# Four-layer transformer kernel: placing matmuls as four 32-row tiles, masks and maxima as 64-row tiles, bias rows in bf16

## What was changed

Placing: the projections' columns are reordered (`spread`), and each placing matmul contracts over 32 rows in place of 128, four of them on the four row groups of the array, writing to four different banks. Their number stays at 48. They come in two halves, each with queries and keys, in place of four. The copies of a half are two of 512 columns on ScalarE and two on VectorE, in place of one of 1024 columns per quarter. Masks are added by four 64x64 matmuls in place of two of 128x128, and the local maxima by matmuls over 64 rows with a copy of the split maxima in each half of the partitions. A bias is one bf16 matmul over 24 rows that hold three bf16 parts, made once at the start. The turn tables of all four engines differ.

```diff
--- before.py
+++ after.py
...
+    halves = lambda a: np.tile(a.reshape(2, 64, -1).transpose(1, 0, 2), (2, 1, 1)).astype(bf16)
+    put("band_qk", halves(np.concatenate([band[0:128, 0:128], band[128:256, 64:256]], 1)))
+    put("band_kq", halves(np.concatenate([band.T[0:128, 0:192], band.T[128:256, 128:256]], 1)))
     caus = np.where(q[None, :128] <= q[:128, None], 0.0, far)
-    put("caus", np.concatenate([caus, caus.T], 1).astype(bf16))
+    put("caus", halves(np.concatenate([caus, caus.T], 1)))
...
-    sel, sel3 = np.zeros((P, 8, P), f32), np.zeros((P, 8, P), f32)
+    sel3 = np.zeros((P, 8, P), f32)
     for h in range(8):
-        sel[h, h] = 1.0
         sel3[h:24:8, h] = 1.0
-    put("sel", sel)
+        sel3[64 + h:88:8, h] = 1.0
...
+    place = np.zeros((4, 2, 2, 8, 2, 3, 2, P), f32)
     for side, kinds in enumerate((PARTS_Q, PARTS_K)):
         for c, part in enumerate(kinds):
-            for h in range(16):
-                for dd in range(8):
-                    place[h * 8 + dd, side, part, h // 2, 64 * (h % 2) + 8 * c + dd] = 1.0
-    put("place", place.reshape(P, 6, 8 * P).astype(bf16))
+            for half in range(2):
+                for hh in range(2):
+                    for dd in range(8):
+                        place[:, half, hh, dd, side, part, half, 64 * hh + 8 * c + dd] = 1.0
+    put("place", place.reshape(P, 6, 2 * P).astype(bf16))
...
+    gate = np.concatenate([i["L1_ffn_bg"].reshape(1, 8), np.zeros((7, 8), f32)])
+    three = np.tile(np.concatenate([np.stack(rows), gate], 1), (3, 1))
+    put("rows", np.concatenate([three, np.zeros((P - 24, DM + 8), f32)]))
...
+        def quarter(hh, half):
+
+            r = slice(64 * hh, 64 * hh + 64)
+            return r, slice(64 * half, 64 * half + 64), w["identb"][r, r]
+
         def row(name):
 
-            return w["sel"][:, ROWS.index(name), :], w["rows"][:]
+            return w["sel3"][:, ROWS.index(name), :], rows3[:, 0:DM]
 
 
         def stats_vector(dve, step, src):
...
-            return [(8 + n, "place", n) for n in range(4)] \
+            return [(8 + 2 * n, "place", n) for n in range(2)] \
...
+        def placed(s, side, high):
+
+            return psum[s][:].rearrange("p (g n) -> p g n", g=4)[:, 2 * high:2 * high + 2, side * SEQ:(side + 1) * SEQ]
+
+        def placed_to(s, side, half, high):
+
+            at = half * 1024 + high * 512
+            return att_buf(s)[side][:, at:at + 512].rearrange("p (g n) -> p g n", g=2)
...
-                    side, half = divmod(n, 2)
-                    rows_ = slice(half * 1024, (half + 1) * 1024)
-                    if stage == "place" and half == 0 and side == 0:
+                    if stage == "place":
                         act.wait_ge(*sig("proj_ready", s).next(act))
-                        act.activation(att_buf(s)[0][:, rows_], psum[s][:, rows_], ACT.Identity)\
-                           .then_inc(*sig("q_copied", s).up())
-                    elif stage == "place" and half == 0:
-                        act.wait_ge(*sig("proj_ready", s).next(act))
-                        act.activation(att_buf(s)[1][:, rows_], psum[s][:, rows_], ACT.Identity,
-                                       bias=w["ones_rows"][:, 0:1]).then_inc(*sig("k_copied", s).up())
+                        act.activation(placed_to(s, 0, n, 0), placed(s, 0, 0), ACT.Identity)
+                        act.activation(placed_to(s, 1, n, 0), placed(s, 1, 0), ACT.Identity,
+                                       bias=w["ones_rows"][:, 0:1]).then_inc(*sig("q_copied", s).up())
                     elif stage == "unit":
                         act.wait_ge(*sig("st_ready", s).next(act))
...
-            def place(s, side, half):
+            def place(s, half):
 
                 parts = att_split(s)[2]
-                if side == 0 and half == 0:
+                if half == 0:
                     pe.wait_ge(*sig("mixes_ready", s).next(pe))
                     pe.wait_ge(*sig("v_copied", s).next(pe))
-                if side == 1:
-                    pe.wait_ge(*sig("q_copied" if half == 0 else "late_copied", s).next(pe))
-                for i in range(4 * half, 4 * half + 4):
+                else:
+                    pe.wait_ge(*sig("q_copied", s).next(pe))
+                    pe.wait_ge(*sig("high_copied", s).next(pe))
+                for side in range(2):
                     for part in range(3):
-                        last = pe.matmul(psum[s][:, i * SEQ:(i + 1) * SEQ], w["place"][:, 3 * side + part, i * P:(i + 1) * P],
-                                         parts[:, part * 512 + side * SEQ:part * 512 + (side + 1) * SEQ],
-                                         start=part == 0, stop=part == 2)
-                last.then_inc(*sig("proj_ready" if half == 0 else "late_placed", s).up())
+                        for g in range(4):
+                            r = slice(32 * g, 32 * g + 32)
+                            last = pe.matmul(bank(s, g, SEQ, side * SEQ), w["place"][r, 3 * side + part, half * P:(half + 1) * P],
+                                             parts[r, part * 512 + side * SEQ:part * 512 + (side + 1) * SEQ],
+                                             start=part == 0, stop=part == 2)
+                            if (side, part, g % 2) == (1, 2, 1):
+                                last.then_inc(*sig("proj_ready" if g == 1 else "high_placed", s).up())
 
             def chunk(s, m):
...
-                if m < 2:
-                    pe.wait_ge(*sig("k_copied" if m == 0 else "late_copied", s).next(pe))
+                if m == 0:
+                    pe.wait_ge(*sig("q_copied", s).next(pe))
+                    pe.wait_ge(*sig("high_copied", s).next(pe))
+                elif m == 1:
+                    pass
...
-                    for hh in range(2):
-                        pe.matmul(o[hh][:, :, qt * P:(qt + 1) * P], w["identb"][:],
-                                  w["caus"][:, 0:P].unsqueeze(1).to_broadcast([P, 2, P]), start=True, stop=False,
-                                  skip_group_check=True)
+                    for half in range(2):
+                        for hh in range(2):
+                            r, keys_, unit_ = quarter(hh, half)
+                            pe.matmul(o[hh][keys_, :, qt * P:(qt + 1) * P], unit_,
+                                      w["caus"][r, half, 0:P].unsqueeze(1).to_broadcast([64, 2, P]), start=True, stop=False,
+                                      skip_group_check=True)
...
-            def late_copies(s, side):
-
-                rows_ = slice(1024, 2048)
-                if side == 0:
-                    dve.wait_ge(*sig("late_placed", s).next(dve))
-                    dve.tensor_copy(att_buf(s)[0][:, rows_], psum[s][:, rows_]).then_inc(*sig("late_copied", s).up())
-                else:
-                    dve.wait_ge(*sig("late_placed", s).next(dve))
-                    dve.tensor_scalar(att_buf(s)[1][:, rows_], psum[s][:, rows_], w["ones_rows"][:, 0:1], None, ALU.add)\
-                       .then_inc(*sig("late_copied", s).up())
+            def copy_high(s, half):
+
+                dve.wait_ge(*sig("high_placed", s).next(dve))
+                dve.tensor_copy(placed_to(s, 0, half, 1), placed(s, 0, 1))
+                dve.tensor_scalar(placed_to(s, 1, half, 1), placed(s, 1, 1), w["ones_rows"][:, 0:1], None, ALU.add)\
+                   .then_inc(*sig("high_copied", s).up())
...
-                    for d, r in both:
-                        last = pe.matmul(d[:, 0:P + LOOK], w["identb"][:], w["band_qk"][:], start=False, stop=True)
+                            pe.matmul(d[:, o:o + n], qT[r, at + q0:at + q0 + P], kT[r, at + k0:at + k0 + n], start=o == 0, stop=False,
+                                      skip_group_check=True)
+                    for half in range(2):
+                        for hh in range(2):
+                            r, rows_, unit_ = quarter(hh, half)
+                            last = pe.matmul(both[hh][0][rows_, 0:P + LOOK], unit_, w["band_qk"][r, half], start=False, stop=True,
+                                             skip_group_check=True)
...
-                for hh in range(2):
-                    pe.matmul(bank(s, hh, LOOK + P), w["identb"][:], w["band_kq"][:], start=False, stop=False)
+                                  start=kt == 0, stop=False, skip_group_check=True)
+                for half in range(2):
+                    for hh in range(2):
+                        r, rows_, unit_ = quarter(hh, half)
+                        pe.matmul(bank(s, hh, LOOK + P)[rows_], unit_, w["band_kq"][r, half], start=False, stop=False,
+                                  skip_group_check=True)
...
-                        last = pe.matmul(bank(s, hh, n, o), w["sel3"][:, 2 * pair + hh, :], rows_[:, q0:q0 + n],
-                                         start=False, stop=o == LOOK)
+                        r = slice(64 * hh, 64 * hh + 64)
```

(116 more changed lines are left out.)

## What the kernel has to compute

```python
# global attention (L1_attn_a, L1_attn_b, L2_attn_a causal, L2_attn_b rotary)
s = jnp.einsum('bthd,bshd->bhts', q, k) * scale
s = jnp.where(mask, s, -1e+30)          # L2_attn_a only
p = jax.nn.softmax(s, axis=-1)
...
# local attention (L0_ffn, called twice, two layers in each call)
sim = jnp.einsum('bhwid,bhwjd->bhwij', bq, bk)
mask = (i < j) | (i > j + WINDOW) | (j == -1)
sim = jnp.where(mask, -jnp.finfo(sim.dtype).max, sim)
attn = jax.nn.softmax(sim, axis=-1)
out = jnp.einsum('bhwij,bhwjd->bhwid', attn, bv)
...
x = x + _L1_ffn_ref(_layernorm(x, axis=-1), L1_ffn_W1, L1_ffn_W2, L1_ffn_Wg, L1_ffn_bg)   # gate: xf @ Wg + bg
```

## Baseline

| what | before |
|---|---|
| median of three runs | 8511.56 us |
| profiled execution: time, span | 8504.99 us, 8503.2 us |
| busy: TensorE matmul, weight load | 5850.2 us (69%), 4072.0 us (48%) |
| busy: VectorE, ScalarE, GpSimd | 4952.5 us (58%), 2675.4 us (31%), 1670.0 us (20%) |
| granted TensorE clock, mean | 0.838 |
| chain of waits, placing matmuls (L724) | 4% of the span |
| local mask matmuls in query order (L1017) | 512 records, 119.3 us busy |
| maxima by the selecting matrix, 128 columns (L1037) | 512 records, 78.0 us busy |
| causal masks (L746 and L794) | 512 records, 55.6 and 55.3 us busy |
| bias rows at L1101, gate bias at L1403 | 256 and 128 records, 49.5 and 23.5 us busy |

### Its profile

How to read it: one execution, slowest core, us unless ns; L and a number is a source line. 1 busy time by engine, 2 the same in 40 slices (tenths; PEclk the granted TensorE clock), 3 DMA queues, 4 the chain that set the end, 5 groups by cost and what they waited for, 6 DMA issues and landing times.

```text
span 8503.2 us, 98076 instructions
## 1 busy us (share of the span) xinstructions
PE 5850.2 (69%) x39554; PEld 4072.0 (48%) x39554; DVE 4952.5 (58%) x9769; ACT 2675.4 (31%) x4124; POOL 1670.0 (20%) x1806
## 2 busy tenths in 40 slices
PE   1679736796367964679646786467864688646886
PEld 0457424564245742456424564245642456424554
DVE  5663566635766356664566645765457654576545
ACT  0324313343133331333313333133331333313333
POOL 3220132101421014210142101421013210132101
PEclk9899868898689986899868997689976899768998
DMA  2000000000000000000000000000000000000000
GB/s 82 1 1 1 1 2 1 1 1 1 2 1 1 1 2 2 1 1 1 1 2 1 1 1 1 2 1 1 1 1 2 1 1 1 3 1 1 1 1 2
DMA packets 20358, 27.64 MB, mean 3 GB/s; under 512 B 4416, under 2 KB 16576, under 8 KB 19520
## 3 DMA queue, kind: packets, MB, share of 16 engines
q1 hardware_dynamic: 19904, 21.37, 0.7%
HBM read 19.27 MB, written 2.10 MB: 3 GB/s over the span
## 4 chain that ended last, share of the span: by engine, by line
PE 54%; DVE 31%; ACT 8%; POOL 4%; issue 2%; SPq 0%; DMA 0%; DVEq 0%; POOLq 0%; ACTq 0%
PE psum L412 6%; PE psum L988 5%; PE psum L1426 5%; PE psum L1444 5%; PE psum L724 4%; PE psum L1059 3%; PE psum L779 3%; PE psum L394 3%; DVE maxima L878 3%; ACT arena L681 2%; PE psum L1027 2%; PE psum L1090 2%; POOL rstd L372 2%; PE psum L801 2%; DVE arena L463 2%
## 5 line engine op out<-in xcount | busy, mean ns | idle before, releaser
L371 POOL TENSOR_SCALAR rstd<-mv 128x2 f32<-128x2 f32 (+3 forms) x496 | 101.6, 205 | 5869.9 <-DVE mv L358 3561.8
L394 PE MATMUL psum<-ident,tok 128*128 128x128 f32 x416 | 112.5, 362 | 929.6 <-DVE tok L501 521.1
L681 ACT ACTIVATE arena<-psum 128x1024 f32<-128x1024 f32 (+1 forms) x512 | 497.1, 971 | 454.7 <-PE psum L801 454.4
L1207 DVE RECIPROCAL arena<-psum 128x256 f32<-128x256 f32 x256 | 449.2, 1755 | 291.5 <-PE psum L1059 291.5
L878 DVE TENSOR_REDUCE maxima<-psum 128x4 f32<-128x1024 f32 (+1 forms) x512 | 571.4, 1149 | 43.1 <-PE psum L752 41.7
L988 PE MATMUL psum<-L0f_wqkv,arena 128*128 128x512 f32 x768 | 459.6, 746 | 143.6 <-DVE arena L1185 109.1
L394 PEld LDWEIGHTS psum<-ident,tok 128*128 128x128 f32 x416 | 55.0, 172 | 1013.5 <-DVE tok L501 531.8
L1426 PE MATMUL psum<-arena,L1f_w 128*128 128x256 f32 x2048 | 524.3, 380 | 0.0
L1444 PE MATMUL psum<-arena,L1f_w 128*128 128x256 f32 x2048 | 522.2, 379 | 0.0
L372 POOL TENSOR_TENSOR rstd<-rstd,minus_half 128x2 f32<-128x2 f32 (+3 forms) x528 | 494.5, 937 | 44.2 <-POOL rstd L371 0.2
L1465 ACT ACTIVATE arena<-psum 128x512 f32<-128x512 f32 x512 | 305.6, 597 | 564.7 <-PE psum L1444 563.4
(11 more groups left out here) (367 smaller groups left out, 13454.7 us busy)
## 6 DMA issues: line engine op xcount, KB each, us to landing
L1f_w<-in_L1f_w SPq DMA_DIRECT2D x2, 2048.0 KB, 10.3
tok<-in_x SPq DMA_DIRECT2D x16, 128.0 KB, 2.2
out<-resid SPq DMA_DIRECT2D x16, 128.0 KB, 1.8
L0f_wqkv<-in_L0f_wqkv SPq DMA_DIRECT2D x2, 768.0 KB, 5.1
place<-in_place SPq DMA_DIRECT2D x1, 1536.0 KB, 7.5
L3b_dec<-in_L3b_dec SPq DMA_DIRECT2D x1, 768.0 KB, 7.8
L0f_w<-in_L0f_w SPq DMA_DIRECT2D x2, 341.0 KB, 5.7
L0a_w<-in_L0a_w SPq DMA_DIRECT2D x2, 256.0 KB, 3.2
```

The source lines that it names most:

```text
L394: last = pe.transpose(psum[s][:, b * BANK + i * P:b * BANK + (i + 1) * P], src(s, i), w["ident"][:])
L681: act.activation(p, src, ACT.Exp, scale=a.scale).then_inc(*sig("exp_done", s).up())
L1207: dve_done(dve, dve.reciprocal(r, o[:, 1]))
```

## Expected

TensorE was taken to bound the kernel most, with 54% of the chain (VectorE 31%). Placing 110, masks and maxima 90 and biases 65 us sum to 265; less 10, this gave 8255 us, between 8120 and 8410.

## Measured

Run time went down by 3.9%.

The kernel with the change takes 8182.5 us (median of four runs, 8174.48 to 8189.24), against 8508.9 us for the kernel before in the same comparison: a ratio of 0.9613, 95% interval 0.9596 to 0.9630 (the two medians alone give 0.9616). That is 326 us less; the profiled execution took 8181.9 us, with a span of 8180.0 us.

What follows compares the result with a forecast made beforehand.

Steps and rivals of the forecast that it cites:

- Row tiles overlap, so placing gets two to three times shorter: Placing on TensorE: a half of 24 matmuls falls from 2.79 us to 0.95 to 1.6, taking 150 to 240 us off.
- The forecast's pace for score matmuls: Scores over 64 rows: eight in 0.61 us, about 0.055 us per further matmul after a first of some 0.27.
- Of this 110 us reach the end, as the copies stand between the halves: Placing: samples wait for copies before their second half, VectorE copies cost some 15 us more, 110 us remain at the end.
- The way to a slower kernel that the prediction named: Tiles overlap little, halves stand bare before copies, turns leave slots waiting: 192 us against 155, ending at 8550; slower 0.03.
- Masks and maxima lose 40% of 526 us on TensorE, and 90 us of it at the end: Local masks, maxima and causal masks as tiles: 210 us less TensorE time, 90 us of it at the end.
- Biases: 100 us off TensorE, 65 at the end: Projection biases: half as many bf16 records cost a third of the float32 ones; 65 us count as VectorE waits.
- The new turns are only a risk: Order of the two slots: no gain counted, only one slot waiting for the other in the argument for a slower kernel.
- A less dense TensorE may be granted a lower clock, some 10 us: TensorE clock may fall below 0.838; 10 us off the summed gain for that and for VectorE and latency binding more.
- Setup changes nothing: Start of the kernel: setup loads less and computes a little more, with no effect on time.

## Looking back

### Why the prediction was right, and where its account was not

The forecast was 8255 us, between 8120 and 8410 us, from three terms: 110 us from the placing, 90 from masks and maxima, 65 from the biases. The kernel takes 8182.5 us, 326 us less than before. The main cause is that TensorE work overlaps or shrinks, together with an order of the two slots that lets the others use it; neither gives the gain alone. With placing, local masks with their maxima, and biases all put back on the full array or in float32, and the new turns kept, the kernel took 8529.7 us, a ratio of 1.0013 to before: these three are worth 0.0400 of the time, 340 us. With the turns of before put back, and all the new instructions kept, it took 8400.4 us, a ratio of 0.9888: under the old order they give 95 us only, and the new order is worth 0.0275, 234 us. (Here and below a ratio is turned into time at 8509 us, and a difference of two ratios is uncertain by some 20 us.) The ratio of 1.0013 hides two terms of opposite sign that the forecast lacked, a gain from the order and a cost that came with placing in halves.

*Row tiles overlap, so placing gets two to three times shorter.* Right in kind, and more than was forecast. Twenty-four placing matmuls took 2.79 us before and 0.83 us after at a granted clock of 1.00, a factor of 3.4; the forecast had 0.95 to 1.6 us. The group's TensorE time fell from 400.6 to 146.5 us, 254 us, just over the forecast 150 to 240. The Trainium skill, "TensorEngine Tiling (Array Packing)", section Theoretical Speedup, gives up to four times for a dimension of at most 32; the trace agrees with 3.4. The forecast's pace for score matmuls was loose (0.61 us for eight, less 0.27 for the first, is 0.049 us for each further one and not 0.055), which would only have made the lower end of its saving larger.

*Of this 110 us reach the end, as the copies stand between the halves.* Near as a net, by luck, as two terms were not seen so large. With the placing alone back on the full array, in the same halves and turns, the kernel took 8396.3 us and the ratio rose from 0.9613 to 0.9882: the tiles are worth 229 us (0.0269). What came with them cost 128 us: a kernel with full-array placing in halves, full-array local masks and float32 biases stood at 1.0013, against 0.9863 for the kernel before with only the local order changed. That difference holds the halves and their copies, and also the causal tiles and the turns of the other stretches, so the price of the halves alone stays open. The net is 101 us. The copies on VectorE took 183.0 us in place of 160.4, 23 more where the forecast had 15. The way to a slower kernel that the prediction named, halves that stand bare before their copies, fits this cost; the overlap paid for it nearly twice over.

*Masks and maxima lose 40% of 526 us on TensorE, and 90 us of it at the end.* Mis-sized. They lost 26%: the local masks went from 241.9 to 174.5 us, the maxima from 173.5 to 124.5, the causal masks from 110.9 to 88.8. With the local ones back on the full array the ratio was 0.9689, so they are worth 65 us (0.0076, with an uncertainty of some 0.0023). The causal ones were not put back alone. With the old turns put back the local stretch (from the first projection of a pair of samples to global attention) was 523.2 us, against 522.7 before the change: there the tiles made it no shorter.

*Biases: 100 us off TensorE, 65 at the end.* Both sizes missed, in opposite directions. The busy time of the groups that the forecast counted fell from 152.9 to 79.4 us, 74 and not 100: half as many records (a float32 matmul stands as two), each a little shorter (for instance 253 ns in place of 342), cost half and not a third. A fourth group that it left out, the bias rows of the value projections, fell from 16.3 to 8.5 us, so 81 us went in all. With float32 biases alone put back the kernel took 8250.7 us, a ratio of 0.9713, so they are worth 85 us at the end (0.0100), as much as the whole of that busy time within the uncertainty. A likely reason, not measured apart, is that most of them stood last before an addition on VectorE and their weight loads went too (at the output projections 66.5 us before, 18.9 after).

*The new turns are only a risk.* This is the step that failed. The prediction gave them no term. The kernel before, with nothing changed but the order of its turns in the local stretch, took 8401.1 us, a ratio of 0.9863 (0.9848 to 0.9878): 117 us less from order alone. ScalarE's exponentials waited 301 us for TensorE in place of 447; on VectorE the waits before the reciprocals and the sums of squares fell from 623 to 329 us while that before the maxima rose from 4 to 206. The three forecast terms, as measured (101, 65 and 85 us), come to 251 us, close to the forecast 265, because their misses offset one another; it is the order that takes the kernel beyond that. (251 and 117 make more than 326, as the tiles and biases undone together cost 340 us and undone singly 379.) In the other direction, the changed kernel with the turns of before kept 95 of 326 us.

*A less dense TensorE may be granted a lower clock, some 10 us.* The fall is there: the mean granted clock went from 0.838 to 0.821, and to 0.814 with the old turns, while full-array placing with all else as after had 0.850. With local masks and maxima, or biases, put back alone it was 0.829 and 0.828, so the shorter placing has the largest part in the fall. By the clock records the time at the lower level of 1.2 GHz rose from 2760 to 2937 us, though the kernel got shorter. At that level the same placing burst took 1.47 us in place of 0.83, and the median of all 128 bursts is 1.04 us. What this cost at the end was not isolated. The Trainium skill, "TensorE: Matmul & The Clock Gate", section The HAM clock gate, names two levels, 1.2 and 2.4 GHz, and says that how busy the array has been decides between them; the trace agrees, as the clock records of this one core show only 0.5 and 1.0.

*Setup changes nothing.* Right: the first projection of the first pair starts at 73.2 us before and 73.3 us after.

### What to carry to other kernels

Where two streams share the engines by a fixed order, cost the order as a term of its own: try the new order with the old instructions, and the new instructions with the old order, before crediting either. Here the order of the local stretch alone gave 1.4%, and under the old order the local stretch gained nothing from the tiles of its masks and maxima. Splitting a short contraction over the row groups paid here in bursts of 24 matmuls of one tile shape (2.79 us became 0.83), and it paid for a schedule that stood at 1.0013 without the tiles and bf16 biases and at 0.9613 with them. After such a change, look at the granted clock too: the shorter bursts left TensorE less busy, and in global attention its mean clock went from 0.844 to 0.776, and stood at 0.845 with the placing alone put back on the full array.

### What the hardware showed that I had not expected

- Faster placing did not speed up what stands around it. In after, four score matmuls over 64 rows took 0.61 us at a granted clock of 0.5 close to the first placing bursts, behind the burst and already ahead of it, while the same four took 0.39 us at a granted clock of 1.0 in the kernel before at that place. In this timeline of TensorE of after, four score matmuls stand behind the placing burst of 1.47 us:

```profile
594.09 0.61 PE L775 MATMUL psum<-arena 64*128 64x256 bf16 x4
```

- Four tiles of 64x64 gained much less than four of 32x128: mask busy time fell by 28% (241.9 to 174.5 us), placing by 63%. The two are not quite alike: the mask matmuls doubled in number (1024 to 2048), so four side by side could halve their time at best, while the placing matmuls stayed 3072, and four side by side could take it to a quarter. Beyond that, masks come in groups of four between float32 scores, placing in bursts of 24. Which of the two, the length of the group or the change of tile shape around it, sets this was not measured.
